# A routed two-expert feed-forward kernel: TensorE's order between the last layer-0 tile and the routed loop rewritten, slot compares split by column over VectorE and GpSimd

## The chip, the cores and the metric

The kernel runs on one core of one Trainium2 chip. The metric is the device time in microseconds; the number to compare is the median of three runs. One further execution was taken with the hardware profiler, and every time stamp below is in microseconds from the start of its span.

## What is computed

The input is 1024 tokens of 256 numbers. Layer 0 turns each token by a 32x32 block picked by a condition, and passes it through a quantised two-matrix network with 1024 inner columns. Layer 1 turns it again and passes it through a mixture of experts: two shared experts that every token takes, and 16 routed ones of which each token takes the best two:

```python
aff = jax.nn.sigmoid(jnp.einsum('bsd,de->bse', x, wa))
topk_p, topk_i = jax.lax.top_k(aff, K)
topk_p = topk_p / jnp.sum(topk_p, axis=-1, keepdims=True)
combine = jnp.sum(jax.nn.one_hot(topk_i, E, dtype=x.dtype) * topk_p[..., None], axis=2)
routed = jnp.einsum('bsed,bse->bsd', _experts_all(x, rg, rgb, rw1, rb1, rw2, rb2), combine)
shared = jnp.sum(_experts_all(x, sg, sgb, sw1, sb1, sw2, sb2), axis=2)
return x + shared + routed
```

An expert is `w2(gelu(g(x)) * w1(x))`, so it needs a gate product, an up product and a down product.

## The kernel before

Tokens lie in 8 tiles of 128. Each engine (TensorE, VectorE, ScalarE, GpSimd, SyncE) runs a list of its own, written out by hand; semaphores tie the lists together. An engine never overtakes its own list, so whatever waits holds back all that stands behind it.

**Drain.** The last turns of the layer-0 pipeline stand outside the loop. For tile g: `down0(g)` is the second layer-0 matrix, after which VectorE's `rows1(g)` (L690) writes the tile; `condition1(g)` multiplies by the layer-1 block; ScalarE's `rows_out(g)` (L471) copies that to `y_sb`; `turny(g)` transposes it and ScalarE's `out_turned(g)` (L481) copies it to `yT_sb`; `logits(g)` multiplies with the router's weights. The logits of tiles 0 to 2, 3 to 5 and 6 to 7 each share a bank, emptied by ScalarE's `affinity(q)` (L486). ScalarE's list is: affinity(0), ..., out_turned(6), affinity(1), rows_out(7), out_turned(7), affinity(2), shared_gate(0), ends, sigmoid, shared_gate(1), ....

**Routing.** VectorE's `choose(q)` (L663 to L672) finds the best two of each token and writes `chosen`. TensorE's `count(q)` counts them by expert; after count(2) VectorE copies the counts (`cntb`, L719). With these TensorE finishes the place of every token (`placed`, L721) and multiplies the ends of each expert's rows (`t_ends`). ScalarE copies the ends (L518), GpSimd takes three small steps (L404 to L406) and writes `past` (L407), and TensorE multiplies `past` to find which expert meets which window of 128 rows. VectorE turns places into `col` and `row`, and compares them with a ramp: `incol` (L726, 256 columns), which GpSimd multiplies into `named` (L410), and `inrow` (L731), 16 groups of 128 columns in two instructions. TensorE's 16 small products of `inrow` with `named` give the list of tokens by slot; VectorE makes `token` of it (L736 to L738), and GpSimd gathers the rows by it (L419).

**Shared pieces.** `shared(n, gate, half)` is a gate or up product of the shared experts. n runs over 0 to 3 (two experts, two halves of the tokens), so there are 16 pieces; each has two products over the inner dimension, each of two matmul instructions in the trace, so that a piece is four. They are TensorE's work between the routing's steps. ScalarE's `shared_gate(n)` (L459) and VectorE's `shared(n)` (L654) empty the banks. The last piece stands right ahead of `turn_rows` (L1031), which transposes gathered rows, and of the routed loop over 31 pairs of expert and window. A second transpose of rows waits for VectorE's last shared(3).

Of the kernel before, what the change touches and what calls it, by code (L numbers as in the profile page):

```python
# [5 lines left out]
P = 128  # L6
B, C, D = 32, 32, 256
NT = B * C // P
BT = P // C
KD = D // P  # L10
F1 = 1024
KF = F1 // P
E, SH, TOPK = 16, 2, 2
# [13 lines left out]
AHEAD = 6  # L27
HIDS, QBUF = 3, 2
PICKED = 2

WCOLS = 3 * D
DO = 2 * D
# [12 lines left out]
def adaln_moe(nc, x, idx, idxrow, table0, tab0, table1, w1t, b1, w2t, b2, wa, wshared, bshared, wfirst, wlast, bdown, out):  # L45
    f32, bf16, i32, u32 = mybir.dt.float32, mybir.dt.bfloat16, mybir.dt.int32, mybir.dt.uint32
    ALU, ACT, AX = mybir.AluOpType, mybir.ActivationFunctionType, mybir.AxisListType

    ctx = ExitStack()
    with ctx:  # L50
# [83 lines left out]
        slotz = sb("slotz", [P, NT * TOPK])  # L134
        near = sb("near", [P, NT * TOPK])
        col = sb("col", [P, NT * TOPK])
# [48 lines left out]
        def group(names):  # L185
            return (sem(n) for n in names.split())
# [3 lines left out]
        d_x, d_blk0, d_blk1 = sems("d_x", 2), sems("d_blk0_", NT), sems("d_blk1_", NT)  # L190
        d_now, d_xr = sems("d_now", AHEAD), sems("d_xr", RING)
        d_pick = sems("d_pick", NT)
        p_const, p_pow, p_zero, p_xb, p_own, p_sum, p_rq0, p_rq1, p_past, p_named = group(
            "p_const p_pow p_zero p_xb p_own p_sum p_rq0 p_rq1 p_past p_named")
        v_own, v_empty, v_same, v_side, v_blk0, v_mean, v_abs, v_var, v_scale0, v_scale1, v_take = group(
            "v_own v_empty v_same v_side v_blk0 v_mean v_abs v_var v_scale0 v_scale1 v_take")
        v_pre, v_max1, v_x1, v_chosen, v_prob, v_count, v_col, v_row, v_token, v_pair, v_pairs, v_mask, v_comb = group(
            "v_pre v_max1 v_x1 v_chosen v_prob v_count v_col v_row v_token v_pair v_pairs v_mask v_comb")
        v_shy, v_base, v_g, v_acc = group("v_shy v_base v_g v_acc")
        v_res = sems("v_res", NT)  # L200
        a_sign, a_h0, a_sq0, a_gelu, a_sq1, a_q1, a_y, a_yT, a_aff, a_shg, a_gl, a_xrT, a_scaled, a_ends, a_sig, a_comb = group(
            "a_sign a_h0 a_sq0 a_gelu a_sq1 a_q1 a_y a_yT a_aff a_shg a_gl a_xrT a_scaled a_ends a_sig a_comb")
# [30 lines left out]
            return M[0][:, 0:512] if q == 1 else T[0][:, :]  # L233

        def shared_gates(n):
            return S[1][:, :] if n % 2 else M[0][:, 0:512]

        def shared_ups(n):
            return T[1][:, :] if n % 2 else M[0][:, 512:1024]

        def fetch(eng, g):
            eng.dma_start(picked[:, g, :], token_out[g * P * TOPK:(g + 1) * P * TOPK, :].rearrange("(p k) d -> p (k d)", k=TOPK)
# [55 lines left out]
        def _(pool):  # L298
# [110 lines left out]
            for n in range(2):  # L409
                nc.gpsimd.tensor_tensor(named[:, :, n, :], incol[:, :, :], value[:, n, :].unsqueeze(2).to_broadcast([P, NT * TOPK, NW]),  # L410
                                        ALU.mult).then_inc(p_named, 1)

            pool.wait_ge(v_token, 1)
            pool.wait_ge(d_y, 16 * NT)
# [144 lines left out]
        def _(dve):  # L559
            own = 0  # L560

            def then(ins):

                nonlocal own
                own += 1
                ins.then_inc(v_own, 1)
                dve.wait_ge(v_own, own)
# [127 lines left out]
            for i in STEPS:  # L695
# [14 lines left out]
                if i >= 2:  # L710
# [14 lines left out]
            then(nc.vector.tensor_scalar(col[:, :], near[:, :], -MAGIC, -float(P), ALU.add, ALU.mult))  # L725
            nc.vector.tensor_tensor(incol[:, :, :], col[:, :].unsqueeze(2).to_broadcast([P, NT * TOPK, NW]),  # L726
                                    iota_w[:, :].unsqueeze(1).to_broadcast([P, NT * TOPK, NW]), ALU.is_equal).then_inc(v_col, 1)
            then(nc.vector.scalar_tensor_tensor(row[:, :], slotz[:, :], P / 2 - 0.5, col[:, :], ALU.add, ALU.add))
            for h in range(2):
                q = slice(h * NT, (h + 1) * NT)  # L730
                nc.vector.tensor_tensor(inrow[:, q, :], row[:, q].unsqueeze(2).to_broadcast([P, NT, P]),  # L731
                                        iota_s[:, :].unsqueeze(1).to_broadcast([P, NT, P]), ALU.is_equal).then_inc(v_row, 1)
            dve.wait_ge(t_pairs, 1)
            nc.vector.tensor_copy(pair_e[:, :], S[0][:, 0:NPX]).then_inc(v_pair, 1)
            dve.wait_ge(t_named, 1)
# [85 lines left out]
        def _(pe):  # L821
            def mm(o, l, r, start=True, stop=True):
                return nc.tensor.matmul(o, l, r, start=start, stop=stop)  # L823
# [29 lines left out]
                        last = mm(M[0][:, n * 512:(n + 1) * 512], qT0[:, g % 2, k, :], w1s[:, k, n * 512:(n + 1) * 512], k == 0, k == KD - 1)  # L853
                last.then_inc(t_mm1, 1)

            def shared(n, gate, half):

                e, o = n % SH, n // SH * 4 * P + half * 2 * P
                at_ = gate_at if gate else up_at
                if not half:  # L860
                    if n == 0 and gate:
                        pe.wait_ge(d_wsh, 16 * (SH + 1))
                        pe.wait_ge(a_aff, 2)
                    elif n == 1:
                        pe.wait_ge(*((a_y, NT) if gate else (a_yT, NT)))
                    elif n >= 2:
                        pe.wait_ge(a_shg if gate else v_shy, n - 1)
                bank = shared_gates(n) if gate else shared_ups(n)
                for k in range(KD):
                    last = mm(bank[:, half * 2 * P:(half + 1) * 2 * P], wsh[:, e, at_(k):at_(k) + F],  # L870
                              yT_sb[:, k, o // P:o // P + 2, :], k == 0, k == KD - 1)
                if half:
                    last.then_inc(t_sg if gate else t_su, 1)

            R = M[1][:, 0:NT * E].rearrange("p (g e) -> p g e", e=E)
# [1 line left out]
            def count(q):  # L877

                pe.wait_ge(v_chosen, q + 1)
                pe.wait_ge(p_const, P_ALL)  # L880
                pe.wait_ge(a_q1, NT)
                G = range(*GROUPS[q])
                for g in G:
                    last = mm(M[1][0:E, 512:513], chosen[:, g, :], ones_b[:, 0:1], g == 0, g == NT - 1)
                if q == len(GROUPS) - 1:
                    last.then_inc(t_count, 1)
                if not q:
                    mm(R, before_b[:, :], zeros_b[:, :], True, False)
                mm(R[:, G.start:G.stop, :], before_b[:, :], chosen[:, G.start:G.stop, :], False, False)
                for g in G:  # L890
                    if g + 1 < NT:
                        mm(R[:, g + 1:, :], ones_b[:, :], chosen[:, g:g + 1, :].to_broadcast([P, NT - 1 - g, E]), False, False)
# [16 lines left out]
            def down0(g):  # L909
                pe.wait_ge(a_q1, g + 1)  # L910
                if g:
                    pe.wait_ge(v_x1, g)
                else:
                    pe.wait_ge(a_h0, NT)
                    pe.wait_ge(a_sign, 2)
                for k in range(KF):
                    last = mm(S[0][:, 0:D], qT1[:, g % QBUF, k, :], w2s[:, k, :], k == 0, k == KF - 1)
                last.then_inc(t_mm2, 1)
# [9 lines left out]
            def turny(g):  # L928
                pe.wait_ge(a_y, g + 1)
                if g:  # L930
                    pe.wait_ge(a_yT, g)
                else:
                    pe.wait_ge(v_mean, 2)
                for k in range(KD):
                    last = nc.tensor.transpose(T_f(1, KD)[:, k, :], y_sb[:, g, k * P:(k + 1) * P], ident_f[:, :])  # L935
                last.then_inc(t_turny, 1)

            def condition1(g):
                pe.wait_ge(v_x1, g + 1)
                pe.wait_ge(d_blk1[g], 16 * BT)  # L940
                if g:
                    pe.wait_ge(a_y, g)
                mm(S[1][:, 0:D], blk1[:, g, :], x1_sb[:, g, :]).then_inc(t_c1, 1)

            def logits(g):
                q = group_of(g)
                pe.wait_ge(a_yT, g + 1)
                if q == 0:
                    pe.wait_ge(v_take, NT)
                    pe.wait_ge(d_wa, 16)  # L950
                elif q == 1:
                    pe.wait_ge(v_pre, NT)
                else:
                    pe.wait_ge(a_aff, 1)
                c = g - GROUPS[q][0]
                for k in range(KD):
                    last = mm(logit_bank(q)[:, c * E:(c + 1) * E], yT_sb[:, k, g, :], wa_sb[:, k, :], k == 0, k == KD - 1)
                last.then_inc(t_logit, 1)
# [20 lines left out]
            turn1(NT - 1)  # L979
            condition1(NT - 2)  # L980
            turny(NT - 3)
            logits(3)
            logits(4)
            down0(NT - 1)
            turny(NT - 2)
            logits(5)
            condition1(NT - 1)
            turny(NT - 1)
            logits(6)
            logits(7)  # L990
            count(0)
            shared(0, True, 0)
            count(1)
            shared(0, True, 1)
            count(2)
            pe.wait_ge(v_count, 1)
            mm(R, cntb[:, :], lows[:, :].unsqueeze(1).to_broadcast([E + 1, NT, E]), False, True).then_inc(t_place, 1)
            mm(M[1][0:E, 768:769], lowi[:, :], cntb[0:E, 0:1]).then_inc(t_ends, 1)
            for half in range(2):
                shared(0, False, half)  # L1000
            pe.wait_ge(p_past, 1)
            pe.wait_ge(v_x1, NT)
            mm(S[0][:, 0:NPX], ones_f[0:E - 1, :], past[0:E - 1, :])
            mm(S[0][:, NPX:2 * NPX], cntb[0:E - 1, :], past[0:E - 1, :]).then_inc(t_pairs, 1)
            for half in range(2):
                shared(1, True, half)
            shared(1, False, 0)
            pe.wait_ge(p_named, 2)
            pe.wait_ge(a_aff, len(GROUPS))
            for n in range(NT * TOPK):  # L1010
                if n == NT:
                    shared(1, False, 1)
                if n % NT == 0:
                    pe.wait_ge(v_row, n // NT + 1)
                last = mm(T[0][:, 0:2 * NW], inrow[:, n, :], named[:, n, :, :], n == 0, n == NT * TOPK - 1)
            last.then_inc(t_named, 1)
            for n in range(2, 2 * SH):
                for gate in (True, False):
                    for half in range(2):
                        shared(n, gate, half)  # L1020
# [130 lines left out]
```

## Time and profile before

| what | value |
|---|---|
| median of 3 runs | 150.88 us (150.17 to 151.0) |
| profiled execution, its time | 151.16 us |
| profiled execution, its span | 149.4 us, mean granted clock 0.953 |
| TensorE matmul busy | 122.4 us (82%), 763 instructions |
| VectorE, GpSimd, ScalarE busy | 94.5, 76.0, 70.4 us |
| drain, routing and shared pieces | about 54 to 79.2 us of the span |
| routed loop | about 80.8 to 127.7 us |

A timeline row has the start, the time and the engine of one instruction, or of several alike merged into one row (x4: four of them). The granted clock (PEclk) is 1.00 at TensorE's full 2.4 GHz and 0.50 at 1.2 GHz.

### The profile page before, as it was taken

Reading aid. Unit: us, or ns where it says so; the run is one execution under the profiler, and the core shown is the slowest. Engines: PE = TensorE matmul, PEld = TensorE weight load, DVE = VectorE, ACT = ScalarE, POOL = GpSimd, SP = SyncE. Lnnn points to the kernel's source line nnn. Section 1 sums busy time; section 2 is a strip of 40 time slices with the busy share of each in tenths; the row PEclk is TensorE's granted clock in tenths of the full one; section 3 lists DMA queues with packets and bytes.
Section 4 is the critical chain, followed back from the end, with each engine's and each line's share of the span. In section 5 each row is a group of like instructions: output and inputs, shape, how many; then the busy total and the mean of one; then the engine's idle time right before and its main releaser. Section 6 shows DMA issues by size and latency. Waiting matters only on the chain.

```text
span 149.4 us, 2886 instructions
## 1 busy us (share of the span) xinstructions
PE 122.4 (82%) x763; PEld 98.1 (66%) x765; DVE 94.5 (63%) x238; ACT 70.4 (47%) x143; POOL 76.0 (51%) x119
## 2 busy tenths in 40 slices
PE   0528776859999998999997999999599999999800
PEld 0205444546777786767886999998599998655400
DVE  2887999996998576349632357555365666322393
ACT  0484799973999963056123654543122222202400
POOL 7740155896659595024375766610047677701730
PEclk9999999996999999599999999999999999999955
DMA  4996000000699311000495698876468862219525
GB/s 135 377 348 214 10 7 7 9 11 11 186 273 368 121 51 51 19 0 0 139 291 175 185 290 266 247 245 157 135 172 278 256 253 105 105 47 330 224 104 177
DMA packets 15980, 23.83 MB, mean 159 GB/s; under 512 B 4811, under 2 KB 9181, under 8 KB 15837
## 3 DMA queue, kind: packets, MB, share of 16 engines
q1 hardware_dynamic: 11197, 14.99, 32.8%
q10 hardware_dynamic: 3232, 4.46, 8.6%
q0 software_dynamic: 1536, 4.20, 8.3%
q8 instruction: 7, 0.11, 0.3%
q14 instruction: 8, 0.07, 0.2%
HBM read 19.44 MB, written 4.19 MB: 158 GB/s over the span
## 4 chain that ended last, share of the span: by engine, by line
PE 65%; DVE 17%; issue 9%; ACT 4%; POOL 1%; DMA 1%; DVEq 0%; ACTq 0%
PE M L823 28%; PE S L823 18%; PE T L823 13%; DVE stats L701 3%; DVE wabs L611 2%; PE T L1031 2%; PE M L925 2%; DVE x_sb L808 2%; DMA idx_sb<-idx 1%; ACT stage L493 1%; DVE stats L606 1%; PE T L935 1%; DVE stage L682 1%; DVE qT L634 1%; DVE stats L600 1%
## 5 line engine op out<-in xcount | busy, mean ns | idle before, releaser
L823 PEld LDWEIGHTS M<-raw,wnow 128*128 128x128 f32 x248 | 32.2, 191 | 3.7 <-issue 2.3
L823 PE MATMUL M<-raw,wnow 128*128 x248 | 32.9, 276 | 1.8 <-issue 1.8
L426 POOL DMA_INDIRECT token_out<-rr,dest x16 | 15.4, 963 | 17.5 <-DVE rr L777 16.3
L535 ACT ACTIVATE stage<-M,wnow 128x128 f32<-128x128 f32 x31 | 11.4, 368 | 24.5 <-PE M L823 22.3
L769 DVE SCALAR_TENSOR_TENSOR stage<-M,wnow,stage 128x128 f32<-128x128 f32 x31 | 10.9, 351 | 18.0 <-ACT stage L535 16.1
L419 POOL DMA_INDIRECT stage<-y_rows,token x16 | 15.5, 970 | 12.1 <-PE T L1031 6.0
L823 PE MATMUL S<-x_sb,blk 128*128 128x256 f32 x32 | 11.7, 474 | 8.4 <-DVE blk L580 5.6
L823 PE MATMUL S<-wdown,stage 128*128 x62 | 18.3, 380 | 0.0
L777 DVE SCALAR_TENSOR_TENSOR rr<-S,mask,rr 128x256 f32 x31 | 15.0, 483 | 3.8 <-PE S L823 3.3
L823 PEld LDWEIGHTS S<-x_sb,blk 128*128 128x128 f32 x32 | 6.2, 222 | 11.5 <-issue 6.1
L344 POOL TENSOR_SCALAR stage<-stage,stats 128x1024 f32<-128x1024 f32 x8 | 9.0, 1120 | 9.3 <-DVE stats L607 9.3
L682 DVE SCALAR_TENSOR_TENSOR stage<-M,stats,b_sb 128x1024 f32<-128x1024 f32 x8 | 10.3, 1283 | 1.6 <-PE M L823 1.3
L823 PE MATMUL M<-w1s,qT 128*128 128x512 bf16 x30 | 9.5, 443 | 2.0 <-DVE stage L682 1.0
L701 DVE TENSOR_REDUCE stats<-stage 128x1 f32<-128x1024 f32 x8 | 9.7, 1213 | 1.5 <-ACT stage L493 1.5
L477 ACT ACTIVATE qT<-M 128x1024 bf16<-128x1024 f32 x8 | 8.2, 1020 | 3.7 <-PE M L925 3.6
L925 PE MATMUL M<-ident_f,stage 128*128 128x128 f32 x64 | 9.3, 292 | 0.7 <-POOL stage L344 0.7
L823 PEld LDWEIGHTS S<-wdown,stage 128*128 128x128 f32 x62 | 9.5, 192 | 0.1
L755 DVE TENSOR_TENSOR x_sb<-x_sb,T 128x256 f32<-128x256 f32 x8 | 3.4, 421 | 9.5 <-PE T L823 9.5
L823 PE MATMUL M<-yT_sb,wsh 128*128 128x256 f32 x32 | 9.2, 435 | 0.0
L823 PE MATMUL T<-wsh,stage 128*128 128x256 f32 x32 | 8.9, 402 | 0.0
L925 PEld LDWEIGHTS M<-ident_f,stage 128*128 128x128 f32 x64 | 7.9, 151 | 1.5 <-issue 0.8
L339 POOL TENSOR_SCALAR rq<-h,stats 128x256 f32<-128x256 f32 x8 | 3.8, 482 | 9.7 <-DVE stats L607 9.7
(161 smaller groups left out, 232.3 us busy)
## 6 DMA issues: line engine op xcount, KB each, us to landing
wnow<-wfirst SPq DMA_DIRECT2D x31, 257.0 KB, 3.7
wdown<-wlast SPq DMA_DIRECT2D x1, 2048.0 KB, 9.6
x_sb<-x ACTq DMA_DIRECT2D x2, 512.0 KB, 6.6
raw<-w1t ACTq DMA_DIRECT2D x1, 1024.0 KB, 5.8
raw<-w2t ACTq DMA_DIRECT2D x1, 1024.0 KB, 8.4
y_rows<-y_sb SPq DMA_DIRECT2D x8, 128.0 KB, 2.3
wdown<-token_out SPq DMA_DIRECT2D x4, 256.0 KB, 5.3
wdown<-token_out ACTq DMA_DIRECT2D x4, 256.0 KB, 5.5
```

What stands on the lines that cost most here:

```text
L339: nc.gpsimd.tensor_scalar(rq0[:, g % 2, :], h0[:, g, :], st[0][:, SCALE, g:g + 1], MAGIC, ALU.mult, ALU.add).then_inc(p_rq0, 1)
L344: nc.gpsimd.tensor_scalar(hid[:, g % HIDS, :], hid[:, g % HIDS, :], st[1][:, SCALE, g:g + 1], MAGIC, ALU.mult, ALU.add).then_inc(p_rq1, 1)
L419: nc.gpsimd.indirect_dma_start(xr[:, w % RING, :], None, y_rows, bass.IndirectOffsetOnAxis(ap=token[:, w:w + 1], axis=0)).then_inc(d_xr[w ...
L426: nc.gpsimd.indirect_dma_start(token_out, bass.IndirectOffsetOnAxis(ap=dest[:, w:w + 1], axis=0), rr[:, w, :], None).then_inc(d_sent, 16)
L477: nc.scalar.activation(qT1[:, g % QBUF, :, :], Q, ACT.Copy, bias=-MAGIC).then_inc(a_q1, 1)
L535: nc.scalar.activation(gl[:, t % 2, :], M[1 - t % 2][:, 0:P], ACT.Gelu, bias=wnow[:, t % AHEAD, GB:GB + 1]).then_inc(a_gl, 1)
L682: nc.vector.scalar_tensor_tensor(pre[:, g % 2, :], M[0][:, :], st[0][:, DEQ, g:g + 1], b1_sb[:, :], ALU.mult, ALU.add).then_inc(v_pre, 1)
L701: nc.vector.tensor_reduce(st[1][:, AMAX, i:i + 1], hid[:, i % HIDS, :], AX.X, ALU.max, apply_absolute_value=True).then_inc(v_max1, 1)
L769: nc.vector.scalar_tensor_tensor(gT[:, t % 3, :], M[1 - t % 2][:, 512:512 + P], wnow[:, t % AHEAD, UB:UB + 1], gl[:, t % 2, :], ALU.add, A ...
L777: nc.vector.scalar_tensor_tensor(here, S[t % 2][:, 0:D], mask[:, t:t + 1], here, ALU.mult, ALU.add).then_inc(v_acc, 1)
L823: return nc.tensor.matmul(o, l, r, start=start, stop=stop)
L925: last = nc.tensor.transpose(Q[:, k, :], hid[:, g % HIDS, k * P:(k + 1) * P], ident_f[:, :])
```

## The change

TensorE's list is reordered and nothing is taken from its products. Down0(7) goes ahead of logits(3) and (4), condition1(7) ahead of logits(5). `shared` can now issue one of its two products. Product 0 of piece (0, gate, 0) goes between logits(6) and logits(7); count(1) follows count(0); other products stand around count(2) and behind the place products. The gates and ups of even n swap halves of their bank. Piece (1, up, 0) goes behind the naming products. Each of the 16 slot compares is an instruction of its own, 12 on VectorE and 4 on GpSimd (behind `named`), and each naming product waits for its own. ScalarE's list is the same.

```diff
@@ shared_gates, shared_ups
-            return S[1][:, :] if n % 2 else M[0][:, 0:512]
+            return S[1][:, :] if n % 2 else M[0][:, 512:1024]
-            return T[1][:, :] if n % 2 else M[0][:, 512:1024]
+            return T[1][:, :] if n % 2 else M[0][:, 0:512]
@@ gpsimd, behind named
+            pool.wait_ge(v_place, 1)
+            for n in range(ROWS_V, NT * TOPK):
+                nc.gpsimd.tensor_scalar(inrow[:, n, :], iota_s[:, :], row[:, n:n + 1], None, ALU.is_equal).then_inc(p_row, 1)
@@ vector, ROWS_V = 12
-            then(nc.vector.scalar_tensor_tensor(row[:, :], slotz[:, :], P / 2 - 0.5, col[:, :], ALU.add, ALU.add))
-            for h in range(2):
-                q = slice(h * NT, (h + 1) * NT)
-                nc.vector.tensor_tensor(inrow[:, q, :], row[:, q].unsqueeze(2).to_broadcast([P, NT, P]),
-                                        iota_s[:, :].unsqueeze(1).to_broadcast([P, NT, P]), ALU.is_equal).then_inc(v_row, 1)
+            nc.vector.scalar_tensor_tensor(row[:, :], slotz[:, :], P / 2 - 0.5, col[:, :], ALU.add, ALU.add).then_inc(v_place, 1)
+            dve.wait_ge(v_place, 1)
+            for n in range(ROWS_V):
+                nc.vector.tensor_scalar(inrow[:, n, :], iota_s[:, :], row[:, n:n + 1], None, ALU.is_equal).then_inc(v_row, 1)
@@ tensor, shared
-            def shared(n, gate, half):
+            def shared(n, gate, half, products=range(KD)):
-                if not half:
+                if not half and 0 in products:
                     if n == 0 and gate:
                         pe.wait_ge(d_wsh, 16 * (SH + 1))
+                        pe.wait_ge(v_pre, NT)
+                        pe.wait_ge(a_yT, 4)
+                    elif n == 0:
                         pe.wait_ge(a_aff, 2)
...
-                if half:
+                if half and KD - 1 in products:
                     last.then_inc(t_sg if gate else t_su, 1)
@@ tensor, the order
+            down0(NT - 1)
             logits(3)
             logits(4)
-            down0(NT - 1)
             turny(NT - 2)
+            condition1(NT - 1)
             logits(5)
-            condition1(NT - 1)
             turny(NT - 1)
             logits(6)
+            shared(0, True, 0, [0])
             logits(7)
             count(0)
-            shared(0, True, 0)
             count(1)
-            shared(0, True, 1)
+            shared(0, True, 0, [1])
             count(2)
+            shared(0, True, 1, [0])
             pe.wait_ge(v_count, 1)
             mm(R, cntb[:, :], lows[:, :].unsqueeze(1).to_broadcast([E + 1, NT, E]), False, True).then_inc(t_place, 1)
             mm(M[1][0:E, 768:769], lowi[:, :], cntb[0:E, 0:1]).then_inc(t_ends, 1)
+            shared(0, True, 1, [1])
             for half in range(2):
                 shared(0, False, half)
             pe.wait_ge(p_past, 1)
...
-            for half in range(2):
-                shared(1, True, half)
-            shared(1, False, 0)
+            shared(1, True, 0)
+            shared(1, True, 1, [0])
             pe.wait_ge(p_named, 2)
             pe.wait_ge(a_aff, len(GROUPS))
             for n in range(NT * TOPK):
-                if n == NT:
-                    shared(1, False, 1)
-                if n % NT == 0:
-                    pe.wait_ge(v_row, n // NT + 1)
+                if n < ROWS_V:
+                    pe.wait_ge(v_row, n + 1)
+                else:
+                    pe.wait_ge(p_row, n - ROWS_V + 1)
                 last = mm(T[0][:, 0:2 * NW], inrow[:, n, :], named[:, n, :, :], n == 0, n == NT * TOPK - 1)
             last.then_inc(t_named, 1)
+            shared(1, True, 1, [1])
+            for half in range(2):
+                shared(1, False, half)
```

## Rows read from the trace of the kernel before

**Rows 1.** The page, part 4: the chain that ended last, shares of the span.
```profile
PE 65%; DVE 17%; issue 9%; ACT 4%; POOL 1%; DMA 1%; DVEq 0%; ACTq 0%
```
**Rows 2.** Windows: the stretch, its length, busy of each engine, PEclk, DMA share, GB/s.
```profile
56.93:60.34 3.41, 2.81 (x22) 2.19 (x20) 1.97 (x13) 1.33 (x4) 1.03 (x2) 1.00 0.22 75
60.34:63.75 3.41, 3.41 (x21) 2.44 (x20) 1.23 (x9) 0.20 (x1) 0.00 (x0) 0.50 0.00 0
```
**Rows 3.** Timeline of the drain: start, us, engine, line, operation, tiles.
```profile
54.25 1.02 ACT L477 ACTIVATE qT<-M 128x1024 bf16<-128x1024 f32 x1 [1.36 <-PE M L925]
...
56.04 0.61 DVE L672 TENSOR_TENSOR chosen<-oneh 128x48 bf16<-128x48 f32 x1
...
57.07 0.48 DVE L690 SCALAR_TENSOR_TENSOR x_sb<-S,stats,x_sb 128x256 f32<-128x256 f32 x1 [0.41 <-PE S L823]
57.09 0.52 PE L823 MATMUL M<-wa_sb,yT_sb 128*128 128x16 f32 x4
...
57.61 0.70 PE L823 MATMUL S<-x_sb,blk 128*128 128x256 f32 x2
57.64 0.21 ACT L486 ACTIVATE aff<-M 128x48 f32<-128x48 f32 x1
...
58.35 0.38 ACT L471 ACTIVATE y_sb<-S 128x256 f32<-128x256 f32 x1 [0.49 <-PE S L823]
```
**Rows 4.** Timeline from the last logits to the place products.
```profile
59.06 1.25 PE L823 MATMUL T<-wa_sb,yT_sb 128*128 128x16 f32 x8
...
60.77 2.06 PE L823 MATMUL M<-yT_sb,wsh 128*128 128x256 f32 x4
...
61.76 0.19 DVE L672 TENSOR_TENSOR chosen<-oneh 128x32 bf16<-128x32 f32 x1
...
64.44 0.20 PE L823 MATMUL M<-ones_b,chosen 128*16 128x1 bf16 x2
...
64.68 0.28 DVE L719 COPY cntb<-M 16x128 f32<-16x128 f32 x1 [2.73 <-PE M L823]
...
65.01 0.48 PE L823 MATMUL M<-lows,cntb 17*128 17x128 f32 x2 [0.23 <-DVE cntb L719]
```
**Rows 5.** Timeline from the gate copy to the first transpose of gathered rows.
```profile
64.61 0.69 ACT L459 ACTIVATE stage<-M,bsh 128x512 f32<-128x512 f32 x1 [4.07 <-PE M L823]
...
65.66 0.16 ACT L518 ACTIVATE ends<-M 16x1 f32<-16x1 f32 x1 [0.36 <-PE M L823]
...
66.83 0.76 POOL L407 TENSOR_SCALAR past<-tidx,ends,after 16x32 f32<-16x32 f32 x1
...
67.40 3.57 DVE L731 TENSOR_TENSOR inrow<-row,iota_s 128x1024 bf16<-128x1024 f32 x2
67.56 1.19 POOL L410 TENSOR_TENSOR named<-incol,value 128x256 bf16<-128x256 f32 x2
...
67.64 0.40 PE L823 MATMUL S<-past,ones_f 15*128 15x32 f32 x2
...
72.25 3.70 PE L823 MATMUL M<-yT_sb,wsh 128*128 128x256 f32 x16
...
75.78 1.89 PE L823 MATMUL S<-yT_sb,wsh 128*128 128x256 f32 x8
...
79.24 0.38 PE L1031 MATMUL T<-ident_f,stage 128*128 128x128 f32 x2
```
**Rows 6.** Groups by line: busy us, mean ns of one, idle before.
```profile
L344 POOL TENSOR_SCALAR stage<-stage,stats 128x1024 f32<-128x1024 f32 x8 | 9.0, 1120 | 9.3 <-DVE stats L607 9.3
...
L339 POOL TENSOR_SCALAR rq<-h,stats 128x256 f32<-128x256 f32 x8 | 3.8, 482 | 9.7 <-DVE stats L607 9.7
...
L788 DVE TENSOR_TENSOR combined<-share 128x128 f32<-128x128 f32 x1 | 0.3, 292 | 0.0
...
L747 DVE TENSOR_TENSOR mask<-at_row,edge 128x31 f32<-128x31 f32 x1 | 0.2, 185 | 0.0
```
**Rows 7.** One line, L731: least, median and longest ns, starts.
```profile
L731 DVE TENSOR_TENSOR inrow<-row,iota_s x2: 1209/1821/2433, 67.4 to 69.8; 128x1024 bf16<-128x1024 f32 x2
```

More of the change, by code:

```diff
@@ L29 @@
 PICKED = 2
+ROWS_V = 12
 WCOLS = 3 * D
@@ L192, in adaln_moe @@
         d_pick = sems("d_pick", NT)
-        p_const, p_pow, p_zero, p_xb, p_own, p_sum, p_rq0, p_rq1, p_past, p_named = group(
-            "p_const p_pow p_zero p_xb p_own p_sum p_rq0 p_rq1 p_past p_named")
+        p_const, p_pow, p_zero, p_xb, p_own, p_sum, p_rq0, p_rq1, p_past, p_named, p_row = group(
+            "p_const p_pow p_zero p_xb p_own p_sum p_rq0 p_rq1 p_past p_named p_row")
         v_own, v_empty, v_same, v_side, v_blk0, v_mean, v_abs, v_var, v_scale0, v_scale1, v_take = group(
@@ L198, in adaln_moe @@
             "v_pre v_max1 v_x1 v_chosen v_prob v_count v_col v_row v_token v_pair v_pairs v_mask v_comb")
-        v_shy, v_base, v_g, v_acc = group("v_shy v_base v_g v_acc")
+        v_shy, v_base, v_g, v_acc, v_place = group("v_shy v_base v_g v_acc v_place")
         v_res = sems("v_res", NT)
@@ L868, in shared @@
                 bank = shared_gates(n) if gate else shared_ups(n)
-                for k in range(KD):
+                for k in products:
                     last = mm(bank[:, half * 2 * P:(half + 1) * 2 * P], wsh[:, e, at_(k):at_(k) + F],
                               yT_sb[:, k, o // P:o // P + 2, :], k == 0, k == KD - 1)
-                if half:
+                if half and KD - 1 in products:
                     last.then_inc(t_sg if gate else t_su, 1)
```

## The prediction

> **What bounds the kernel now.** I read the chain that ended last first: TensorE holds 65% of it [rows 1]. Then the timeline between the drain and the routed loop, the only stretch that the diff touches, read backwards from its end. TensorE reaches the first transpose of gathered rows at 79.24 [rows 5]. The last shared pieces stand ahead of it without a gap: 16 matmuls take 3.53 us from 72.25 to the next group at 75.78, 0.22 us each, so a piece of four is 0.88 and a single product 0.44; the last 16 fill 75.78 to 79.24. The loop then starts at a fixed distance and is TensorE's too, so what the change does to that 79.24 moves the end one for one. I call it E. Nothing behind it is edited.
>
> TensorE's own work from the last logits to E is the same in both kernels. What can be won is its holes and its slow stretch. The windows show the slow one: after 56.93 to 60.34, in which it was busy 2.81 of 3.41 us, mostly with short products, the granted clock is 0.50, that is 1.2 GHz, from 60.34 to 63.75 [rows 2]; four shared matmuls need 2.06 us there [rows 4]. The timeline shows the long wait of the routing: the last `chosen` is written at 61.95, but VectorE gets its counts only at 64.68, 2.73 us later, since count(2) stands behind two shared pieces [rows 4].
>
> **The drain, part by part.** Down0(7) no longer stands behind logits(3) and (4). It is ready when ScalarE's copy of 54.25 ends, at 55.27. Its eight matmuls fill 0.87 us, as the eight from 56.00 did, so they end near 56.2 and `rows1(7)` could start, but VectorE is in `chosen` until 56.65 [rows 3]. So the tile is written by 57.15 instead of 57.55 (57.07 + 0.48). TensorE has meanwhile done eight logits (0.13 each by the four in 0.52, some less in a row: 0.9) and two transposes (0.2), until 57.3. Condition1(7) runs 57.3 to 58.0, not 57.61 to 58.31: 0.3 gained.
>
> It is lost at the next step. Logits(5) now stand behind condition1(7), at 57.84 to 58.4. ScalarE's list is untouched: affinity(1), which waits for logits(5), stands ahead of rows_out(7). Before it ran at 57.64 in ScalarE's idle time. Now it can start at 58.45, takes 0.21, and `y` of tile 7 starts at 58.68 instead of 58.35 [rows 3]: 0.33 late. Logits(6) follow 0.33 late, at 59.4; then 0.52 for them and 0.44 for the new product, and logits(7) start at 60.35. They ended at 60.31 before [rows 4]; with four in 0.52 plus a tail of 0.1 they now end at 60.97, and some 0.3 later if the clock is at 0.50 again. Its work before 60.34 is no denser than before (down0(7) has left that window, one product has entered), so I take the slow stretch as staying: last `chosen` at 61.95 + 0.95 = 62.9.
>
> **The counts.** Count(2) is now alone in the way: counts reach VectorE 0.3 us after `chosen`, as 64.44 to 64.68 shows, at 63.2 instead of 64.68 [rows 4]. But a product is issued ahead of the place products: 0.44 at full clock, 0.88 at half, behind the rest of count(2) at 63.25. TensorE gets to them at about 64.0; call this P, before 65.01 [rows 4]. A gain of 1.0. Had the clock not fallen P would be 63.4.
>
> **ScalarE's order gives it back.** `past` needs the ends that ScalarE copies, and that copy stands behind shared_gate(0). Before, shared_gate(0) began at 64.61, ahead of the place products, and the ends were copied at 65.66, P + 0.65 [rows 5]. Now shared_gate(0) waits for the last product of gate piece 0, issued behind the ends' product: P + 0.56 (0.48 and the small one) + 0.44 + tail 0.15 = P + 1.15; its 0.69 us follow, and the copy starts at P + 1.86 = 65.9, 0.2 later than before although P is 1.0 earlier. From copy to the product with `past` stay 1.98 us (65.66 to 67.64; `past` is 0.76 of it), then 67.9. TensorE has two pieces until P + 2.76 and then nothing until P + 3.87: a new hole of 1.1 us.
>
> **Naming.** GpSimd's `named` (1.19) follows `past` and ends at P + 5.1 = 69.1. Then come its four compares. That operation, with 128 columns on GpSimd, is not in this trace. Nearest are its other one-pointer ones: 1120 ns for 1024 columns, 482 for 256 [rows 6], a line of 0.83 ns a column on 0.27 us, which gives 376 ns at 128. Lower bound: 0.2 us, a little under that line's fixed part; upper bound: 0.76, `past` itself, the only compare on this engine, with 32 columns and two pointers [rows 5]. I take 0.38, by tensor type and pointer count nearest to the rows of [rows 6]: four make 1.5, at 70.6 (bounds 69.9 and 72.1). TensorE, which behind `past` has 0.56 us of products, 1.32 us of shared ones and 0.3 of naming ones, is there at P + 6.05 = 70.05, so it waits 0.5 us.
>
> VectorE's twelve compares start at P + 2.4, as 67.40 stood to 65.01. Each lies between 0.15 us (1209 ns over eight groups [rows 7]) and 0.29 (another 128-column one [rows 6]); small instructions of 0.185 support the middle, and I take 0.20: done at P + 4.8 = 68.8, or at 69.9 by the upper bound. They are hidden: TensorE comes for them at 69.75 and GpSimd's are later. The old form had one more cost, gone off the path as well: of two equal instructions one took 2433 ns and the other 1209, the first beside 1.19 us of GpSimd's `named` [rows 5, 7]; VectorE stood still for that time.
>
> The Trainium skill weighs on this twice. VectorE: DVE Perf Modes, section "The perf-mode tier table", lets a one-input fp32 operation in SBUF run at two elements a cycle and a two-input one at one; by it the twelve would end some 0.8 us sooner. Against the change speaks its section "The TRN2 errata", which says that each SBUF instruction pays a fixed extra and advises tiles of 512 elements and more. Neither alters my sum, as these twelve end ahead of GpSimd. GPSIMD Engine Reference, section "8. Key points", says that engine contends with VectorE in a two-port mode too; no row here shows it for a one-input compare, and by a stall of 1.2 us the twelve would end at 70.0, still not last.
>
> **Sum.** Last compare 70.6. From there 42 matmuls stand ahead of E (one product, two up pieces moved behind the naming, eight later pieces): 2 + 8 + 32, times 0.22, is 9.2. E = 79.8 against 79.24: 0.6 us later. The earlier tables help nobody: the gathers begin about 2 us sooner, but TensorE does not wait for them at 79.24. The profiled execution took 151.16 us, 1.76 over its span, and would take 151.8. It lies 0.28 over the median of the runs shown; on that median of 150.88 the forecast is 151.5 us. I call within 0.5% (0.75 us) no change; it is also about what a measurement here can tell.
>
> **Rivals.**
> *Holes close (faster).* The clock does not fall, or a short way, and GpSimd's steps are near their lower bounds. For it: the product put before logits(7) and the 2.73 us wait that surely goes. Against: ScalarE's order. With P at 63.4 and compares of 0.2 the last is at 69.45, E 78.65, 0.6 gained; if `past` too takes nearer the 0.2 of the other GpSimd steps, 1.2 gained. All holes closed are worth 1.9 (E 77.3). I put it at 149.8.
> *GpSimd's compare is dear (slower).* Place: the last four naming products. At 0.76 us each the last is at 72.1, 1.5 later than in my sum: 2.1 us over before, 153.0 on the median. It decides from 0.42 us a compare (then the loss is over 0.75). For it: `past`. Against: `past` has two pointers and is one single case.
> *A second slow stretch (slower).* The new holes of 1.1 and 0.5 us lie where TensorE was without a gap. If the clock falls to 0.50 once more for as long as 60.34 to 63.75, some 1.7 us of work are added: 153.2. Against: what stands around the holes are long shared matmuls, not the short ones that filled 56.93 to 60.34.
> The Trainium skill's TensorE: Matmul & The Clock Gate, section "HAM oscillation", warns of idle gaps longer than these; by it the second fall does not come.
>
> **Chances.** Forecast 0.50 (151.5, own range 150.9 to 152.2; 0.37 no change, 0.13 slower), holes close 0.28 (0.24 faster, 0.04 no change), dear compare 0.15, second stretch 0.07. So faster 0.24, no change 0.41, slower 0.35. The range runs from the rival of closed holes at 149.8 to that of the dear compare at 153.0; outside lie the last part of each, about 2 in 10.
>
> **What would show it.** In the changed profile: condition1(7) about 0.3 us earlier but `y` of tile 7 later, behind affinity(1); counts on VectorE 0.3 us behind `chosen`; the ends' copy on ScalarE right behind the 0.69 us gate copy; a hole on TensorE ahead of `past`; GpSimd's compares ending after VectorE's. The forecast falls if ScalarE's gate copy does not hold the ends, if a GpSimd compare is far from 0.38 us, or if the granted clock between 60 and 70 us differs from before.

## The result and the profile after: 1% slower

The changed kernel takes 152.49 us in the median of 21 runs (150.3 to 156.99), the kernel before 150.42 in 21 runs beside it (148.52 to 153.82). The medians divide to 1.014; the ratio given here, 1.0099 with a 95% interval of 1.0063 to 1.0134, and every ratio below, compares only the fast runs of each kernel (within some 1.5% of its own fastest), which places a set of four or six runs loosely. The forecast was 151.5 and "no change". The measured 152.49 lies in the whole range, 149.8 to 153.0, and outside the forecast's own 150.9 to 152.2; the side that came true is the one that had 0.35.

Whole times of this kernel scatter more than the change moves them, for two reasons that the profiles show. Condition1(6), ahead of which nothing is edited, starts between 53.29 and 56.37 us in the 13 profiles. One part of that lies between 17 and 21 us: eight of TensorE's matmuls there take about 0.63 us each in the three profiles of the changed kernel and in the one with all compares on VectorE, and 0.38 in the nine others. Where no other slow clock lies ahead, condition1(6) comes at 55.05 with these slow matmuls and at 53.29 without. The instructions up to there are the same, and what decides it no run shows. And TensorE's clock falls to 0.50 for some 3.4 us (in one profile for 10.2) at places that differ from one execution to the next. So I measure one stretch: from condition1(6)'s start to E, the first transpose of gathered rows. I compare profiles in which the clock stays at 1.00 in it; where only one with a slow clock is at hand, I say so. The first pair of profiles both had the slow clock in it: 79.24 - 54.43 = 24.81 before, 82.22 - 56.05 = 26.17 changed. A second profile of before and a third of the changed kernel have a full clock throughout it, and carry the argument.

Windows of the kernel before, full clock: from condition1(6) to the place products (P), from there to the end of naming, from there to E. Columns as in [rows 2].
```profile
53.29:62.38 9.09, 8.26 (x65) 6.51 (x65) 5.57 (x35) 3.42 (x9) 3.53 (x6) 1.00 0.08 29
62.38:69.62 7.24, 7.14 (x49) 5.80 (x49) 5.37 (x9) 4.12 (x7) 2.56 (x6) 1.00 0.01 2
69.62:76.61 6.99, 6.99 (x39) 6.12 (x35) 3.62 (x13) 1.37 (x2) 4.07 (x4) 1.00 0.80 273
sum 23.32, PE 22.39 PEld 18.43 DVE 14.56 ACT 8.91 POOL 10.16; mean PE 7.46 PEld 6.14 DVE 4.85 ACT 2.97 POOL 3.39
```
The same three of the changed kernel, full clock.
```profile
55.05:63.58 8.53, 7.60 (x63) 6.10 (x63) 5.50 (x35) 2.95 (x8) 3.54 (x6) 1.00 0.09 31
63.58:71.23 7.65, 5.82 (x41) 4.50 (x41) 5.42 (x19) 3.71 (x6) 5.12 (x10) 1.00 0.01 2
71.23:80.38 9.15, 9.15 (x43) 8.02 (x44) 3.71 (x13) 2.06 (x3) 4.10 (x4) 1.00 0.74 231
sum 25.33, PE 22.58 PEld 18.61 DVE 14.63 ACT 8.73 POOL 12.76; mean PE 7.53 PEld 6.20 DVE 4.88 ACT 2.91 POOL 4.25
```
The stretch grew by 2.01 us while TensorE's work in it stayed (22.39 and 22.58). Up to P 0.56 is won. From P to the end of naming TensorE does 1.3 us less work and takes 0.41 longer: 1.83 us of holes where there were 0.10. The work put behind naming, ten matmuls, then comes on top: 9.15 instead of 6.99. As wholes these two profiles differ by 3.84 us: 1.76 ahead of condition1(6), 2.01 in the stretch, 0.07 behind it. That the whole times of the kernels differ by the stretch and not by the part ahead of it is likely and not shown: the fastest run of each, 150.30 and 148.52, are 1.78 apart.

Timeline of the changed kernel, full clock, the lines that answer to [rows 3 to 5].
```profile
58.99 0.38 ACT L475 ACTIVATE y_sb<-S 128x256 f32<-128x256 f32 x1
...
63.58 0.48 PE L826 MATMUL M<-lows,cntb 17*128 17x128 f32 x2
...
64.92 0.69 ACT L463 ACTIVATE stage<-M,bsh 128x512 f32<-128x512 f32 x1 [3.60 <-PE M L826]
65.51 0.14 ACT L522 ACTIVATE ends<-M 16x1 f32<-16x1 f32 x1
65.98 3.61 DVE L735 TENSOR_SCALAR inrow<-iota_s,row 128x128 bf16<-128x128 f32 x12
66.80 0.62 POOL L408 TENSOR_SCALAR past<-tidx,ends,after 16x32 f32<-16x32 f32 x1
67.40 1.26 POOL L411 TENSOR_TENSOR named<-incol,value 128x256 bf16<-128x256 f32 x2
67.48 0.40 PE L826 MATMUL S<-past,ones_f 15*128 15x32 f32 x2 [0.93 <-POOL past L408]
...
68.66 2.48 POOL L415 TENSOR_SCALAR inrow<-iota_s,row 128x128 bf16<-128x128 f32 x4
...
71.19 0.19 PE L826 MATMUL T<-named,inrow 128*128 128x32 bf16 x1 [0.39 <-POOL inrow L415]
...
80.38 0.38 PE L1041 MATMUL T<-ident_f,stage 128*128 128x128 f32 x2
```
And the kernel before, full clock, the same steps.
```profile
61.98 0.69 ACT L459 ACTIVATE stage<-M,bsh 128x512 f32<-128x512 f32 x1 [2.58 <-PE M L823]
...
62.38 0.48 PE L823 MATMUL M<-lows,cntb 17*128 17x128 f32 x2 [0.23 <-DVE cntb L719]
...
63.03 0.16 ACT L518 ACTIVATE ends<-M 16x1 f32<-16x1 f32 x1 [0.36 <-PE M L823]
...
65.01 0.40 PE L823 MATMUL S<-past,ones_f 15*128 15x32 f32 x2
...
69.42 0.35 PE L823 MATMUL T<-named,inrow 128*128 128x32 bf16 x8
```
Count from P. The ends are copied at P + 0.65 before and P + 1.93 now, right behind the gate copy of 0.69 us. The products with `past` start at P + 2.63 and P + 3.90, the second time after a hole. The last naming product starts at P + 7.6, behind GpSimd's fourth compare, while VectorE's twelfth ends at P + 6.0 (69.59). What TensorE waited for in the stretch, changed kernel, full clock (total us, times, longest):
```profile
PE S L826 <- POOL past L408: 0.9, 1, 0.9
PE T L826 <- POOL inrow L415: 0.8, 2, 0.4
PE T L941 <- ACT y_sb L475: 0.6, 1, 0.6
```
The compares, one line each (least, median and longest ns):
```profile
L735 DVE TENSOR_SCALAR inrow<-iota_s,row x12: 273/293/678, 66.0 to 69.3; 128x128 bf16<-128x128 f32 x12
...
L415 POOL TENSOR_SCALAR inrow<-iota_s,row x4: 593/612/700, 68.7 to 70.5; 128x128 bf16<-128x128 f32 x4
```
In the first changed profile GpSimd has entered the chain that ended last, where [rows 1] had 1% of it:
```profile
PE 63%; DVE 17%; issue 9%; POOL 5%; ACT 4%; DVEq 0%; POOLq 0%; ACTq 0%
```
That share alone proves little: in the two profiles with a full clock it is 4% in the changed kernel and 3% in the kernel before. The waits above are the evidence.

### The profile page after: what moved, and what is told of

The parts are those of the page before. It is cut to its first block, busy times and chain, and to the rows that moved or that the text cites. A ratio compares the mean times of both kernels' runs of the same rounds, so it can differ in the third digit from the quotient of the medians.

```text
span 153.8 us, 2900 instructions
## 1 busy us (share of the span) xinstructions
PE 126.0 (82%) x763; PEld 100.9 (66%) x765; DVE 94.7 (62%) x248; ACT 70.3 (46%) x143; POOL 79.0 (51%) x123
## 4 chain that ended last, share of the span: by engine, by line
PE 63%; DVE 17%; issue 9%; POOL 5%; ACT 4%; DVEq 0%; POOLq 0%; ACTq 0%
PE M L826 27%; PE S L826 17%; PE T L826 12%; DVE stats L705 3%; DVE wabs L615 2%; PE T L1041 2%; PE M L931 2%; DVE x_sb L811 2%; POOL inrow L415 2%; ACT stage L497 1%; DVE stats L610 1%; PE T L941 1%; DVE stage L686 1%; DVE qT L638 1%; DVE stats L604 1%
## 5 line engine op out<-in xcount | busy, mean ns | idle before, releaser
L826 PEld LDWEIGHTS M<-raw,wnow 128*128 128x128 f32 x248 | 33.6, 198 | 3.9 <-issue 2.4
L826 PE MATMUL M<-raw,wnow 128*128 x248 | 34.1, 283 | 1.8 <-issue 1.8
L826 PE MATMUL S<-x_sb,blk 128*128 128x256 f32 x32 | 12.5, 503 | 8.3 <-DVE blk L584 5.6
L826 PE MATMUL S<-wdown,stage 128*128 x62 | 18.8, 389 | 0.0
L826 PEld LDWEIGHTS S<-x_sb,blk 128*128 128x128 f32 x32 | 6.8, 241 | 11.5 <-issue 6.1
L826 PE MATMUL M<-w1s,qT 128*128 128x512 bf16 x30 | 10.1, 468 | 1.9 <-DVE qT L638 1.0
L826 PE MATMUL M<-yT_sb,wsh 128*128 128x256 f32 x32 | 9.8, 452 | 0.0
```

## The experiments

Theory A: ScalarE's untouched order holds the ends. Theory B: the compares on GpSimd are what is late.

**Ends first.** On the changed kernel, ScalarE:
```diff
+            act.wait_ge(t_ends, 1)
+            nc.scalar.activation(ends[:, 0:1], M[1][0:E, 768:769], ACT.Copy).then_inc(a_ends, 1)
             shared_gate(0)
-            act.wait_ge(t_ends, 1)
-            nc.scalar.activation(ends[:, 0:1], M[1][0:E, 768:769], ACT.Copy).then_inc(a_ends, 1)
```


> The changed kernel with ScalarE's copy of the ends moved ahead of shared_gate(0). Theory A (ScalarE's order gives the gain back): the copy starts about 0.1 us behind the ends' product, so past, named and GpSimd's compares come 1.2 us or more earlier (0.69 us of gate copy and 0.5 us of waiting for its product go), the hole ahead of the products with past closes, and the time falls by 1.0 to 1.5 us against the changed kernel: ratio to before 1.000 to 1.003. Theory B (the compares on GpSimd are the loss, whatever comes ahead of them): they still end 2.4 us behind named, and the gain stays under 0.5 us, ratio 1.007 or more.

Measured: ratio 1.0069 (1.0014 to 1.0125), median 150.61 us. Its profile has a full clock; the stretch is 78.68 - 54.41 = 24.27, which is 1.06 under the 25.33 of the changed kernel. Timeline:
```profile
62.94 0.48 PE L826 MATMUL M<-lows,cntb 17*128 17x128 f32 x2
...
63.58 0.16 ACT L521 ACTIVATE ends<-M 16x1 f32<-16x1 f32 x1 [2.90 <-PE M L826]
...
65.33 4.00 DVE L735 TENSOR_SCALAR inrow<-iota_s,row 128x128 bf16<-128x128 f32 x12
65.48 1.19 POOL L411 TENSOR_TENSOR named<-incol,value 128x256 bf16<-128x256 f32 x2
...
66.67 2.58 POOL L415 TENSOR_SCALAR inrow<-iota_s,row 128x128 bf16<-128x128 f32 x4
67.57 2.00 PEld L826 LDWEIGHTS T<-named,inrow 128*128 128x128 bf16 x16
67.79 1.89 PE L826 MATMUL T<-named,inrow 128*128 128x32 bf16 x16
```
The copy is back at P + 0.64 and `named` starts at P + 2.54, but the 16 naming products still take 1.89 us, where 0.56 is enough when none waits. So in the trace theory A holds for half of the loss. What holds the naming products here is VectorE: its first compare, beside `named`, takes 1.59 us, its twelfth ends at 69.33, and the sixth to the twelfth naming product start about 0.2 us apart as its compares end. GpSimd's four end at 69.25, so that the last four products follow at once. Theory B as it was put is therefore not what is left in this version. The ratio does not tell the theories apart: A had named 1.000 to 1.003, B 1.007 or more, and the interval reaches from one to the other. It overlaps the changed kernel's too.

**All compares on VectorE** (`ROWS_V = 16`).

> The changed kernel with all 16 slot compares on VectorE (ROWS_V = 16). In the changed kernel VectorE starts one each 0.2 us, is held 1.4 us by named, and ends at 70.65, GpSimd's four end at 72.98. Theory B: the four cost 0.8 us more on VectorE instead of 2.4 behind named, so the last is ready 1.5 us earlier and the time falls by about 1.5 us, ratio to before about 1.000. Theory A alone, with GpSimd's compares seen as cheap: under 0.5 us. Both can hold, since they stand in one chain; then each of the two edits gives its own part.

Measured: ratio 1.0137 (1.0052 to 1.0222). Its profile has the slow clock in the stretch (65.6 to 69.0), as the first two of the changed kernel (65.2 to 68.6 and 65.4 to 68.9), each from 0.6 to 0.7 us behind P: 80.98 - 56.37 = 24.61, against 26.17 and 25.66 of those. VectorE's compares and TensorE's naming:
```profile
67.29 4.34 DVE L735 TENSOR_SCALAR inrow<-iota_s,row 128x128 bf16<-128x128 f32 x16
...
71.43 0.56 PE L826 MATMUL T<-named,inrow 128*128 128x32 bf16 x16
```
No naming product waits any more, so in these traces GpSimd's four are worth 1.0 to 1.6 us, as the 1.5 that was expected. At full clock it may be less, since TensorE, slowed ahead of naming here, would come for the last compares earlier. The whole times don't show the gain: a ratio of 1.000 was expected, the measured one is above the changed kernel's, and with six runs and an interval 1.7% wide the two overlap. So this stays a reading of the trace.

**y(7) first.** On ScalarE rows_out(7) ahead of affinity(1):
```diff
-            affinity(1)
             rows_out(NT - 1)
+            affinity(1)
             out_turned(NT - 1)
```


> The changed kernel with rows_out(7) ahead of affinity(1) on ScalarE. If the wait of y(7) behind logits(5) and affinity(1) is on the path: y(7) starts 0.3 to 0.5 us earlier, as do logits(7), the last chosen and everything behind, ratio to before 1.006. Rival: TensorE's new product ahead of logits(7) or VectorE sets that time, and nothing moves: 1.010.

Measured: ratio 1.0106 (1.0006 to 1.0206), too wide to tell the 1.006 of the one expectation from the 1.010 of the other. The stretch at full clock is 79.29 - 54.42 = 24.87, 0.46 less than 25.33. `y` of tile 7 starts 3.48 us behind condition1(6), not 3.94:
```profile
57.90 0.39 ACT L475 ACTIVATE y_sb<-S 128x256 f32<-128x256 f32 x1
```

**The order alone.** The changed kernel with the two wide compares of before and none on GpSimd:
```diff
-            for n in range(ROWS_V):
-                nc.vector.tensor_scalar(inrow[:, n, :], iota_s[:, :], row[:, n:n + 1], None, ALU.is_equal).then_inc(v_row, 1)
+            for h in range(2):
+                q = slice(h * NT, (h + 1) * NT)
+                nc.vector.tensor_tensor(inrow[:, q, :], ...).then_inc(v_row, 1)
```


> The changed kernel with the slot compares of before: two VectorE instructions of 8 groups, no compare on GpSimd, TensorE's order as changed. This is the reordering alone. They take 1.2 us each, 3.6 with named's stall, from 2.4 us behind the place products: done by P + 6.0 or, since named now comes later, at named's end plus little. If the compares' split is the loss: ratio to before 0.998 to 1.001. If the order is the loss: 1.006 or more.

Measured: ratio 1.0237 (1.0146 to 1.0328), the slowest of all. Its profile has the slow clock from 70.2 to 73.6, in the stretch of 27.04, so only what lies ahead of that is read. GpSimd, then VectorE, from the timeline of each:
```profile
65.37 1.29 POOL L406 TENSOR_SCALAR ends<-ends 16x1 f32<-16x1 f32 x1
66.74 1.04 POOL L407 TENSOR_SCALAR ends<-ends 16x1 f32<-16x1 f32 x1
...
65.34 2.36 DVE L733 TENSOR_TENSOR inrow<-row,iota_s 128x1024 bf16<-128x1024 f32 x2
```
GpSimd's one-column steps, 0.24 and 0.22 us in the kernel before, take 1.29 and 1.04: each is held to the end of a wide two-input compare. In the kernel before they were over when the compares began; with the ends late the two meet. TensorE waits 2.53 us for `past`, where the changed kernel has 0.93, and its first naming product starts at P + 7.66. So the split belongs to the new order: short compares hold these steps less (0.30 and 0.31 in the changed kernel at full clock).

**The split alone.** The kernel before with the 12 and 4 compares, each naming product waiting for its own; TensorE's and ScalarE's order as before.

> The kernel before with the compares' split alone: 12 on VectorE, 4 on GpSimd, each naming product waiting for its own, TensorE's and ScalarE's orders as before. Theory A (the order is the loss: it lets the ends come after the compares have begun): here the ends come early, GpSimd's compares end near 6.3 us behind the place products, TensorE's second half of naming is due at 7.0, nothing is waited for, ratio to before 0.998 to 1.002. Theory B (the split itself costs, by VectorE and GpSimd holding each other): 1.005 or more.

Measured: ratio 1.0164 (1.0099 to 1.023). E comes 76.62 - 53.30 = 23.32 us after condition1(6), as in the kernel before to 0.01: as theory A says, up to there the split costs nothing, and GpSimd's compares end at P + 6.3 as expected. The ratio is on theory B's side all the same (1.005 or more). In the profile the second transpose is late:
```profile
69.75 13.44 SPq L288 DMA_DIRECT2D wnow<-wfirst  x9
...
76.62 0.38 PE L1036 MATMUL T<-ident_f,stage 128*128 128x128 f32 x2
...
78.51 0.44 PE L1036 MATMUL T<-ident_f,stage 128*128 128x128 f32 x2 [1.51 <-DMA stage<-y_rows,token]
```
1.89 us lie between the two, 1.17 in the kernel before. It waits for a gather. The first is issued at 70.73 and the second at 72.27, as in the kernel before (70.72 and 72.26), but the first lands at 76.14 and not at 75.41. VectorE's `pair_e` and the weights' loads behind it come 0.4 us later, 1.0 us ahead of the gathers and not 1.4. Whether that delays them is not shown: with the causes together, below, the loads come 0.8 us ahead, and the first gather lands at 75.17; with the holes filled they come 2.3 us ahead, and it lands at 76.17. In the changed kernel's own profiles the two transposes are 1.17 apart, so this cost is not in its 1%. The profile is 2.4 us longer than the kernel before's at full clock. 0.7 of that is this wait; the other 1.7 lie in the loop, where TensorE's clock was at 0.50 from 105.7 to 109.1. Why four runs all came out at 151.0 or more stays open.

**The two unedited kernels again.**

> The kernel before once more, unedited, for a second profile. The stretch from condition1(6)'s start to the first transpose of gathered rows is 24.81 us in the first profile, with a slow clock from 60.34 to 63.75 in it, and 26.17 in the changed kernel's, with a slow clock in it too. If the clock stays at full in that stretch here: 23.2 to 23.5 us by my sum (four shared matmuls at 0.88 instead of 1.98 and 1.35), and then the changed kernel's 24.9 with a full clock (seen with y first) is 1.5 us longer, as the whole times are. If the stretch stays at 24.8 with a full clock, the loss lies elsewhere.

> The changed kernel unedited, for a profile with a full clock in the stretch from condition1(6) to the first transpose: 25.2 to 25.4 us, against 23.32 in the kernel before at full clock, so that the change costs 1.9 to 2.0 us there, and not the 1.36 that two profiles with slow stretches give.

Measured: 23.32 and 80.38 - 55.05 = 25.33, both with a full clock, as shown above. A second profile of the changed kernel had the slow clock in the stretch:

> The changed kernel once more, unedited, for a second profile. With a full clock in the stretch from condition1(6) to the first transpose of gathered rows: 25.2 to 25.4 us (24.87 with y first plus its 0.45). With a slow stretch in it, 26.2 again.

Measured: 81.85 - 56.19 = 25.66.

**Pieces ahead of naming.** The changed kernel with 1.3 us of products back ahead of naming:
```diff
-            shared(1, True, 0)
-            shared(1, True, 1, [0])
+            for half in range(2):
+                shared(1, True, half)
+            shared(1, False, 0)
...
-            shared(1, True, 1, [1])
-            for half in range(2):
-                shared(1, False, half)
+            shared(1, False, 1)
```


> The changed kernel with three products moved back ahead of naming, as the kernel before had them: product 1 of piece (1, gate, 1) and piece (1, up, 0), 1.3 us at full clock. ScalarE's and GpSimd's lists as changed. If the loss is TensorE waiting for late compares with its own work put behind them: the hole before naming (1.4 us between the twelfth and the last naming product where the clock is full) shrinks by about 1.1 us, and the stretch from condition1(6) to the first transpose is 24.1 to 24.3 us at full clock (25.0 with a slow stretch in it). If the hole is not what costs, the stretch stays at 25.3 (26.2).

Measured: ratio 1.0044 (0.9995 to 1.0093), median 150.76. Its profile had the slow clock in 10.2 us of the stretch (60.3 to 70.5; the stretch is 26.99), so the 24.1 to 24.3 that was expected is not tested, and only its shape is used: the 16 naming products stand in 0.56 us without a wait, as GpSimd's last compare ends (73.86). At full clock TensorE would come there a little earlier. The ratio is half of the changed kernel's 1%, without touching what is late, but the two intervals overlap.

**The causes together, bf16 ramp.** Ends first, y(7) first, all 16 on VectorE, and `iota_s` in bf16.

> The changed kernel with ScalarE's copy of the ends ahead of shared_gate(0), y(7) ahead of affinity(1), all 16 compares on VectorE, and their ramp in bf16, so that a compare has 16-bit tensors on both sides. If such a compare takes half the time or less (0.1 us one after the other instead of 0.197), all are done by 4 us behind the place products, TensorE meets no hole before naming, and the stretch from condition1(6) to the first transpose is 22.3 to 22.8 us: 0.7 to 1.0 us under the kernel before, ratio 0.993 to 0.996. If it takes as long as in fp32: 23.2 and ratio 0.999 to 1.002.

Measured: ratio 1.001 (0.9963 to 1.0058), stretch 77.99 - 54.44 = 23.55 at full clock, 0.75 over the upper end of the 22.3 to 22.8 that was expected if a compare takes half the time. It does not: a compare took 241 ns, not 281, and one came each 0.16 us, not each 0.1; the one beside `named` took 1.40 us.

**Holes filled.** That, with the three products ahead of naming, and `pair_e` copied in the middle of the compares:
```diff
+                if n == 7:
+                    dve.wait_ge(t_pairs, 1)
+                    nc.vector.tensor_copy(pair_e[:, :], S[0][:, 0:NPX]).then_inc(v_pair, 1)
```


> The version with a bf16 ramp, the ends' copy first, y(7) first and all 16 compares on VectorE, and now also the three products ahead of naming and VectorE's copy of pair_e between the eighth and the ninth compare. In it TensorE had 1.1 us of waiting among the naming products (16 of them spread over 1.48 us, 0.4 of work). They close: the stretch from condition1(6) to the first transpose falls from 23.55 to 22.4 to 22.6 us, 0.8 under the kernel before at full clock, and the expert weights' loads start near 68.5 instead of 69.7, ahead of the gathers. Ratio to before 0.992 to 0.997. If the gathers then land after TensorE asks for them, up to 0.7 us of it is lost again at the second transpose, as with the split alone (1.89 us between the first two transposes instead of 1.17).

Measured: ratio 0.9892 (0.9818 to 0.9965), median 149.42 us: faster than the kernel before, from six runs. Timeline:
```profile
63.16 0.16 ACT L521 ACTIVATE ends<-M 16x1 f32<-16x1 f32 x1 [2.90 <-PE M L827]
...
65.06 1.19 POOL L411 TENSOR_TENSOR named<-incol,value 128x256 bf16<-128x256 f32 x2
...
67.36 0.18 DVE L738 CAST pair_e<-S 128x32 int32<-128x32 f32 x1
67.46 1.38 DVE L735 TENSOR_SCALAR inrow<-iota_s,row 128x128 bf16<-128x128 bf16 x8
67.79 1.03 PE L827 MATMUL T<-yT_sb,wsh 128*128 128x256 f32 x4
68.43 17.49 SPq L288 DMA_DIRECT2D wnow<-wfirst  x11
68.66 0.56 PE L827 MATMUL T<-named,inrow 128*128 128x32 bf16 x16
...
76.91 0.38 PE L1041 MATMUL T<-ident_f,stage 128*128 128x128 f32 x2
```
The stretch is 76.91 - 54.44 = 22.47, 0.85 under the kernel before and 2.86 under the changed one. TensorE comes to naming as the last compare ends, the weights' loads start at 68.43, and the second transpose follows at 78.08, 1.17 behind the first. The stretch is in the 22.4 to 22.6 that was expected.

Two numbers taken apart from each other agree here. The fastest run of a version lies above or below the fastest run of the kernel before in the same session by 0.90 us with the ends first, 0.27 with the causes together and -0.93 with the holes filled; the stretches at full clock say 0.95, 0.23 and -0.85.

## Why the prediction was right in its mechanism and short in size

**The drain.** Right in kind: condition1(7) comes 0.33 us earlier, and `y` of tile 7 gains nothing by it, since it stands behind logits(5) and affinity(1). The experiment puts that wait at 0.46 us. I had it end 0.33 us late against before; it is level (3.94 us behind condition1(6), 3.92 before). The last `chosen` is 0.15 us late (7.48 and 7.33 behind condition1(6)), not the 0.66 of my full-clock sum.

**The counts.** VectorE has them 0.3 us behind the end of `chosen`, as forecast. But the gain at P was mis-sized: I took 1.0 us, from a profile in which the slow clock of 60.34 to 63.75 lay on the shared pieces ahead of count(2), and supposed that it would stay there. It does not; in the changed kernel's first profile it lay at 65.2 to 68.6. At full clock the 2.73 us wait of [rows 4] is only 1.25 in the kernel before, and the gain is 0.56.

**ScalarE's order.** Right, to 0.07 us: the copy at P + 1.93 (forecast P + 1.86), `past` at P + 3.90 (P + 3.87), and moving it returns 1.06.

**Naming.** The term that was too small. I took 376 ns for a compare on GpSimd; it takes 612, and the four 2.48 us instead of 1.5. My line ran through 256 and 1024 columns of another operation; whether the operation or the short row makes the difference, no run shows. `past` pointed the right way, and the rival of the dear compare, with its price of 760, came about two thirds true. VectorE's compares came each 0.20 us, as taken, but the twelfth ended at P + 6.0 and not at P + 4.8: beside `named` VectorE lost the 1.2 us that the prediction had named as possible and left out of the sum. TensorE came for the compares at P + 5.86, so they were hidden by little. The Trainium skill's GPSIMD Engine Reference, section "8. Key points", says that GpSimd contends with VectorE's instructions in a two-port mode or with two inputs in SBUF; this trace agrees for a one-input compare, one of which lasted 1694 ns beside 1.19 us of `named` in the first changed profile (whether it runs in such a mode no run shows). It was without price there, but with the ends first it is what TensorE waits behind, and in the order-alone experiment the same sharing, the other way round, cost GpSimd's two steps over 1.8 us.

**The sum.** 42 matmuls from the last compare to E were to take 9.2 us and took 9.15. The gathers, which were to begin about 2 us sooner, begin 0.15 sooner (17.28 us behind condition1(6) against 17.43), without price, as nothing waits for them there. At full clock for both, the gain at P is 0.44 smaller than forecast and GpSimd's compares cost about 1.0 more. That makes 0.6 into 2.0, which is what the two profiles differ by (2.01). The timed kernels differ by 1% or 1.5 us, in their medians by 2.1. So what failed is the size of two terms of the sum: the gain at P, 1.0 taken and 0.56 found, and a compare on GpSimd, 0.38 taken and 0.61 found. With them the label failed: no change was the likeliest, slower was true. That the time still lies in the range owes to the rival of the dear compare, whose 153.0 is its upper end, and not to the sum. The rival of a second slow stretch is not borne out: profiles of both kernels show one slow stretch or none in this part, and the third changed profile had none beside holes of 0.9 and 0.8 us.

## What to carry to other kernels

When one engine's list is reordered, read the lists that it feeds: here a 0.69 us copy that nobody needed stood ahead of a 0.14 us one on which the routing hung, and that order cost 1.06 us, because its input had been moved and it had not. Work put behind a wait is not saved but comes after it; keep enough of it ahead to reach the time at which the last input is ready. And if a profile shows a slow clock on the path, price the change once with it and once without before counting its removal as gain.

## What the runs showed of the hardware

- A one-column step on GpSimd is held until a two-input VectorE compare of 1024 columns ends (0.24 us became 1.29), and VectorE stands still through GpSimd's two-input products (a 0.28 us compare became 1.69).
- A 128-column compare against a per-partition scalar costs 0.20 us on VectorE in fp32 and 0.16 with a bf16 ramp, one behind the other; on GpSimd 0.59 once VectorE has ended its own, 0.64 to 0.66 beside VectorE's compares.
- TensorE's granted clock was at 0.50 for about 3.4 us at different places in executions of one kernel: 33.0 and 60.3 us in one profile of before, nowhere before the tail in the other, which is 2.5 us shorter (149.4 and 146.9). In one profile of the version with pieces ahead it stayed there for 10.2 us.
- Eight matmuls between 17 and 21 us took 0.63 us each in four profiles and 0.38 in nine, with the same instructions ahead of them; the column of the granted clock reads 1.00 there in both, so that it has to be read together with the time of one matmul.
